# Lone edges joined one pair of tiles ahead, and seven groups for edge tiles, in a graph network kernel

### Which function is being tuned?

```python
h = jnp.maximum(_layernorm(x, axis=-1), 0.0)
out1 = jax.ops.segment_sum(edge_attr, col, num_segments=n)      # edge_attr: 200000 x 96
cnt = jax.ops.segment_sum(jnp.ones((edge_attr.shape[0], 1), edge_attr.dtype), col, num_segments=n)
out2 = jax.ops.segment_max(edge_attr, col, num_segments=n)
out2 = jnp.where(cnt > 0, out2, jnp.zeros_like(out2))
out3 = out1 / jnp.maximum(cnt, 1.0)
h = jnp.concatenate([h, out1, out2, out3, u[batch]], axis=1)
h2 = jax.nn.relu(h @ W1 + b1) @ W2 + b2                          # 1024 hidden, 256 out
x = x + (h2 + h)
...
x = x + _L1_gnn_ref(jnp.maximum(_layernorm(x, axis=-1), 0.0), edge_index, ...)
```

### Which lines change?

POOL's gathers of a pair now start once VectorE has joined the pair two before (a count of `mids`), and gather the four lone-edge rows first and the two rows of last pairs behind them; the index copies and lone-edge gathers of pairs 0 and 1 are issued ahead of the wait for the repaired chain heads. The eight joins leave `features` for `joined_edges`, which works on the pair after the next, between the copies of the two projected tiles; pairs 0 to 2 are joined ahead of their features. Both results stay in `mid`, so the product with `has` takes 192 columns instead of 96. In the edge stage FULL_AT is one group later, EDGES_AT seven groups behind it instead of five, and all that is placed relative to the last of them moves three groups.

```diff
@@ -713,8 +713,8 @@
 
             return -(-JB * (b + 1) // COUNTS) - 1
 
-        FULL_AT = {PAIR * counted_by(b) + 5: b for b in range(NBL)}
-        EDGES_AT = {g + 5: b for g, b in FULL_AT.items()}
+        FULL_AT = {PAIR * counted_by(b) + 6: b for b in range(NBL)}
+        EDGES_AT = {g + 7: b for g, b in FULL_AT.items()}
         END_AT = max(EDGES_AT)
         TURN_AT = -(-END_AT // PAIR)
         NODES_AT, BEGUN_AT, ITEMS_AT, ROW_AT = END_AT + 4, END_AT + 7, END_AT + 10, END_AT + 13
@@ -1367,27 +1367,42 @@
 
         @block.gpsimd
         def _(g):
-            def step(at, n):
-                if n is not None and n >= NS:
-                    return
-                if n is None or n >= 2:
-                    g.wait_ge(feat_ready, at.n - 1)
+            def numbers(at):
                 g.tensor_copy(idx[:, at.par, :, :], keep["gather"][:, :, bass.ds(at.n * 2, 2)]).then_inc(idx_ready, 1)
                 g.wait_ge(idx_ready, at.n + 1)
                 g.sem_inc(passed, 1)
+
+            def lone_edges(at):
+                for t in range(2):
+                    for i in range(2):
+                        g.indirect_dma_start(
+                            out=lone_ea[:, at.par, t, i, :], out_offset=None, in_=io["ea"],
+                            in_offset=bass.IndirectOffsetOnAxis(ap=idx[:, at.par, 1 + i, t:t + 1], axis=0),
+                        ).then_inc(agg_in[at.par], 16)
+
+            def last_pairs(at):
                 for t in range(2):
                     g.indirect_dma_start(
                         out=agg[:, at.par, t, :], out_offset=None, in_=dr["rows"],
                         in_offset=bass.IndirectOffsetOnAxis(ap=idx[:, at.par, 0, t:t + 1], axis=0),
                     ).then_inc(agg_in[at.par], 16)
-                    for i in range(2):
-                        g.indirect_dma_start(
-                            out=lone_ea[:, at.par, t, i, :], out_offset=None, in_=io["ea"],
-                            in_offset=bass.IndirectOffsetOnAxis(ap=idx[:, at.par, 1 + i, t:t + 1], axis=0),
-                        ).then_inc(agg_in[at.par], 16)
-
+
+            def step(at, n):
+                if n is not None and n >= NS:
+                    return
+                g.wait_ge(mids, at.n * 8 - 8)
+                numbers(at)
+                lone_edges(at)
+                last_pairs(at)
+
+            early = [At(0, n) for n in range(min(2, NS))]
+            for at in early:
+                numbers(at)
+                lone_edges(at)
             g.wait_ge(keep["fix_out"], 16)
-            all_steps(g, step, first=0)
+            for at in early:
+                last_pairs(at)
+            all_steps(g, step, first=2)
 
         @block.tensor
         def _(pe):
@@ -1570,31 +1585,37 @@
                 v.tensor_tensor(x1b[:, at.par, :, :], x1[:, at.par, :, :],
                                 g2b[:, :].unsqueeze(1).to_broadcast([P, 2, XF]), ALU.add).then_inc(x1b_ready, 1)
 
+            def joined_edges(at, n):
+
+                v.wait_ge(agg_in[at.par], at.half * 96 + 96)
+                if n is None or n >= 1:
+                    v.wait_ge(feat_ready, at.n)
+                lone = lambda i, j: keep["lone"][:, i, bass.ds(j, 1)]
+                kinds = ((ALU.mult, ALU.add), (ALU.add, ALU.max))
+                for t in range(2):
+                    for m, (op0, op1) in enumerate(kinds):
+                        v.scalar_tensor_tensor(out=mid[:, 0, t, m, :], in0=lone_ea[:, at.par, t, 0, :],
+                                               scalar=lone(2 * m, at.n * 2 + t), in1=agg[:, at.par, t, m * EF:(m + 1) * EF],
+                                               op0=op0, op1=op1).then_inc(mids, 1)
+                for t in range(2):
+                    for m, (op0, op1) in enumerate(kinds):
+                        v.wait_ge(mids, at.n * 8 + (2 * t + m + 1))
+                        v.scalar_tensor_tensor(out=mid[:, 1, t, m, :], in0=lone_ea[:, at.par, t, 1, :],
+                                               scalar=lone(2 * m + 1, at.n * 2 + t), in1=mid[:, 0, t, m, :],
+                                               op0=op0, op1=op1).then_inc(mids, 1)
+
             def features(at):
 
-                v.wait_ge(agg_in[at.par], at.half * 96 + 96)
-                lone = lambda i, j: keep["lone"][:, i, bass.ds(j, 1)]
+                v.wait_ge(mids, at.n * 8 + 8)
                 for t in range(2):
                     j = at.n * 2 + t
-                    for m, (op0, op1) in enumerate(((ALU.mult, ALU.add), (ALU.add, ALU.max))):
-                        v.scalar_tensor_tensor(out=mid[:, 0, t, m, :], in0=lone_ea[:, at.par, t, 0, :], scalar=lone(2 * m, j),
-                                               in1=agg[:, at.par, t, m * EF:(m + 1) * EF], op0=op0, op1=op1).then_inc(mids, 1)
-                for t in range(2):
-                    j = at.n * 2 + t
-                    for m, (op0, op1) in enumerate(((ALU.mult, ALU.add), (ALU.add, ALU.max))):
-                        v.wait_ge(mids, at.n * 8 + (2 * t + m + 1))
-                        to = feat[:, at.par, t, 0:EF] if m == 0 else mid[:, 1, t, 1, :]
-                        v.scalar_tensor_tensor(out=to, in0=lone_ea[:, at.par, t, 1, :], scalar=lone(2 * m + 1, j),
-                                               in1=mid[:, 0, t, m, :], op0=op0, op1=op1).then_inc(mids, 1)
-                for t in range(2):
-                    j = at.n * 2 + t
-                    v.wait_ge(mids, at.n * 8 + (2 * t + 6))
-                    v.tensor_scalar(feat[:, at.par, t, EF:2 * EF], mid[:, 1, t, 1, :],
+                    whole = mid[:, 1, t, :, :]
+                    v.tensor_scalar(feat[:, at.par, t, 0:2 * EF], whole.rearrange("p m f -> p (m f)"),
                                     has[:, bass.ds(j, 1)], None, ALU.mult)
-                    v.tensor_scalar(feat[:, at.par, t, 2 * EF:2 * P], feat[:, at.par, t, 0:EF - R],
+                    v.tensor_scalar(feat[:, at.par, t, 2 * EF:2 * P], whole[:, 0, 0:EF - R],
                                     inv[:, bass.ds(j, 1)], None, ALU.mult)
                     ins = v.tensor_scalar(feat[:, at.par, t, 2 * P:3 * P].rearrange("p (g r) -> p g r", g=4),
-                                          feat[:, at.par, t, EF - R:EF].unsqueeze(1).to_broadcast([P, 4, R]),
+                                          whole[:, 0, EF - R:EF].unsqueeze(1).to_broadcast([P, 4, R]),
                                           inv[:, bass.ds(j, 1)], None, ALU.mult)
                 ins.then_inc(feat_ready, 1)
 
@@ -1717,6 +1738,8 @@
                     add_first(at, 1)
                 if front:
                     inverse(nxt, 0)
+                    if n is not None and n <= 1:
+                        joined_edges(nxt, n + 1)
                     features(nxt)
                 if mlp:
                     add_first(at, 2)
@@ -1740,6 +1763,8 @@
                         v.tensor_copy(keep["als"][:, bass.ds(prev.n * 2 + t, 1), :].rearrange("p o h -> p (o h)"),
                                       pGo[:, XF:XF + H])
                         v.tensor_copy(grow[:, prev.par, t, :], pGo[:, 0:XF + H]).then_inc(go_copied, 1)
+                        if t == 0 and (n is None or n + 2 < NS):
+                            joined_edges(at.plus(2), None if n is None else n + 2)
                         if n is not None and t == 0:
                             item_part(n)
                             lists_copied(n)
```

### Where does the old version spend its time?

One profiled execution on the slowest core, in us unless ns is written; L12 is line 12 of the kernel. 1 busy time (PEld: TensorE's weight loads), 2 busy tenths in 40 slices (PEclk: granted clock), 3 DMA queues, 4 the chain that ended last, 5 costly groups with the idle time before them and its releaser, 6 DMA issues. The chain is left out here.

```text
span 7106.0 us, 84425 instructions
## 1 busy us (share of the span) xinstructions
PE 4609.6 (65%) x21954; PEld 3378.5 (48%) x21954; DVE 4250.0 (60%) x11584; ACT 2611.4 (37%) x7524; POOL 3827.3 (54%) x3877
## 2 busy tenths in 40 slices
PE   6776999996555555555555557466666666666663
PEld 5664777774444444444444445344444444444442
DVE  8888776665455555555555558555555555555557
ACT  7884222221444444444444445222222222222221
POOL 1344332223666666666666663566666666666661
PEclk8778999997777777777777778777777777777776
DMA  8888343333343443444344343433333443433336
GB/s 324 334 343 332 109 155 114 112 110 96 111 118 115 118 116 114 118 114 119 116 117 115 112 119 109 122 116 114 116 116 112 118 117 112 118 117 113 115 113 238
DMA packets 391575, 997.72 MB, mean 140 GB/s; under 512 B 106882, under 2 KB 199222, under 8 KB 378630
## 3 DMA queue, kind: packets, MB, share of 16 engines
q0 software_dynamic: 175200, 469.15, 24.0%
q1 hardware_dynamic: 206070, 471.33, 18.9%
q10 hardware_dynamic: 9904, 52.57, 1.8%
HBM read 804.75 MB, written 187.99 MB: 140 GB/s over the span
## 5 line engine op out<-in xcount | busy, mean ns | idle before, releaser
L247 POOL DMA_INDIRECT rows<-table_d,idx x3328 | 3211.9, 965 | 1894.0 <-issue 889.9
L290 PE MATMUL pG<-rows,onehot 128*128 128x264 f32 (+1 forms) x6656 | 2349.3, 500 | 343.6 <-issue 255.2
L489 DVE TENSOR_TENSOR acc<-acc,pG 128x264 f32 (+1 forms) x3328 | 1414.5, 425 | 1929.2 <-DMA rows_d<-begin_e 845.3
L290 PEld LDWEIGHTS pG<-rows,onehot 128*128 128x128 f32 x6656 | 1543.2, 248 | 947.2 <-issue 592.9
L350 ACT ACTIVATE onehot<-pQ 128x1024 f32<-128x1024 f32 (+1 forms) x512 | 442.4, 864 | 2230.6 <-DMA g2b<-in_g_b 1645.2
L357 ACT ACTIVATE rows<-rows 128x64 f32<-128x64 f32 (+1 forms) x4480 | 1251.8, 367 | 4.9 <-issue 0.6
L264 PE MATMUL pQ<-k_nrow,drow 128*128 128x128 bf16 x3328 | 327.2, 248 | 631.4 <-ACT onehot L350 630.8
L271 PE MATMUL pS<-adt,onehotT 128*128 x3328 | 296.3, 171 | 526.0 <-issue 519.9
L264 PEld LDWEIGHTS pQ<-k_nrow,drow 128*128 128x128 bf16 x3328 | 250.4, 111 | 650.9 <-ACT onehot L350 641.6
L945 PE MATMUL pH<-hT_pre,w1h 128*128 128x256 f32 x1568 | 463.4, 460 | 119.3 <-ACT hT_pre L805 105.0
L271 PEld LDWEIGHTS pS<-adt,onehotT 128*128 128x128 bf16 x3328 | 220.2, 97 | 559.8 <-issue 518.9
(11 more groups left out here) (324 smaller groups left out, 5262.7 us busy)
## 6 DMA issues: line engine op xcount, KB each, us to landing
onehotT<-drow_d SPq DMA_DIRECT2D x128, 832.0 KB
ea<-in_ea SPq DMA_DIRECT2D x98, 768.0 KB
rows_d<-run SPq DMA_DIRECT2D x97, 768.0 KB
rows<-table_d,idx POOLq DMA_INDIRECT x3328
pre_d<-pre ACTq DMA_DIRECT2D x49, 1024.0 KB
pre_in<-pre_d SPq DMA_DIRECT2D x49, 1024.0 KB
hrow_c<-table_d SPq DMA_DIRECT2D x98, 256.0 KB
tab<-tab_d SPq DMA_DIRECT2D x64, 260.0 KB
```

The costliest lines, as they stand in the source:

```text
L247: g.indirect_dma_start(out=rows[:, at.par, k, 0:XF + H], out_offset=None, in_=table, in_offset=bass.IndirectOffsetOnAxis(ap=idx[:, at.par, ...
L290: mm = pe.matmul(pG[(k + 2 * at.par) % 4][:, 0:W], onehot[:, k, :], rows[:, at.par, k, :], start=True, stop=True)
L489: v.tensor_tensor(to, to, pG[(k + 2 * at.par) % 4][:, 0:W], ALU.add).then_inc(added, 1)
```

### How fast was the old version?

| What | Value |
|---|---|
| Time, median of three (lowest to highest) | 7107.45 us (7106.6 to 7108.05) |
| Profiled execution: its time, its span | 7107.77 us, 7106.0 us |
| Busy over the span: TensorE, VectorE, ScalarE, POOL | 65%, 60%, 37%, 54% |
| Stretch 180 to 745 us: TensorE, VectorE, ScalarE busy; clock; DMA share | 406.81, 476.30, 390.93 of 565 us; 0.80; 0.86 |
| Stretch 940 to 1540 us (node steps): TensorE, VectorE, ScalarE busy; clock; DMA share | 562.29, 412.60, 143.26 of 600 us; 1.00; 0.37 |
| Node step: start of the sum of residual and second layer, and the next one | 1499.84, 1519.94 us |
| The next step: first join of lone edges, first product with `has` | 1526.03, 1527.87 us |

### What happened to the run time?

Change in run time: -0.47%.

The changed kernel takes 7087.44 us (median of 12 runs, 7052.05 to 7098.72) against 7108.13 us of the kernel before (12 runs, 7104.95 to 7116.04) on the same chips: a ratio of 0.9953, 95% interval 0.9936 to 0.9970. That is faster by 21 us, where 69 us were forecast. The median tells only half of it: the twelve runs fall into two groups, five from 7052 to 7058 us and seven from 7087 to 7099 us, with nothing between. The profiled execution (7052.35 us) belongs to the lower group; a second one, 7090.52 us, is of the upper group and stands under the experiments as "the changed kernel again".

What follows compares the result with a forecast made beforehand. TensorE was taken to bound the node stage's steady steps, VectorE the edge stage. Steps -41, node stage's start +6 and edge stage -34 sum to -69 us: 7038 us, 8 times in 10 between 7014 and 7064.

Steps and rivals of the forecast that it cites:

- forecast gain of 34 us in the edge stage: Edge stage: net -34 us, from 43 us of removed waits less what returns through late item gathers, DMA engines and ScalarE.
- VectorE sets the time in the edge stage: Edge stage: VectorE's waits for gathered edges (35.9 us) and ScalarE's counts (7.4 us) are covered, -43 us.
- ScalarE and the transfers give back 5 us: Edge stage: the DMA engines, 86% busy there, and ScalarE may return 5 us of the gain.
- The way to slower that it named: Transfers hold the edge stage, its 43 us only move, the steps gain nothing: 7131 us; chance of slower 0.02.
- POOL's item gathers come 4 us late: Edge stage's end: item gathers start about 19 us later against 18.5 us of slack; POOL's landing some 4 us late.
- The steps win 1.0 us each: Node stage: about 1.0 us won in 41 of 48 steps, -41 us.
- The three waits of TensorE for VectorE's features: Node steps: features' transposes (14.7 us), those sharing h1T's bank (18.6), second layer's start (9.2); 1.09 us a step should go.
- The few early steps with list work: Node stage: in some seven early steps list work already fills the idle stretch, so no gain was counted.
- The start of the node stage loses 6 us: Node stage's start: the first pair's last gather comes tenth instead of sixth, +6 us.

Runs made afterwards that it cites:

- the changed kernel again: The changed kernel run once more with no edit, for a second trace: 7090.52 us.

### Why the prediction missed: the direction held, its two largest terms did not

**The main cause.** The forecast gain of 34 us in the edge stage is there in some runs and not in others, and most runs are of the second kind: of twelve runs of the changed kernel five took 7052 to 7058 us (the lower group) and seven 7087 to 7099 us (the upper group, which holds the median). With the edge stage's part of the change alone, seven of ten runs took 7096 to 7104 us and three 7062 to 7067 us, against 7108.76 us before. VectorE entered the node stage at 690.8 us in the kernel before, at 648.9 us in the changed kernel's trace of 7050.6 us, and at 686.3 us in its trace of 7088.7 us; the stages behind differ by less than a microsecond between those two. That 37.5 us is, to 3 us, the distance of the two groups' medians. What takes the gain away in the upper group is a loop of ScalarE and TensorE, slowed by TensorE's clock.

**VectorE sets the time in the edge stage, so 43 us of its waits go.** This step failed. The waits were real and they went, but in most runs they were not what held the stage back. ScalarE and TensorE go round a loop for each pair of node tiles (statistics, turn, product, eviction, three counts). With the clock granted at 0.75 of 2.4 GHz, that is half of the time at the lower level of 1.2 GHz, the loop takes 13.65 us in the kernel before and in the upper group alike, and VectorE must wait for it somewhere: for counts and gathered edges before (43.3 us, and 21.6 us for ScalarE's roots), for the roots after (58.8 us). Where the clock is granted at 0.91, the loop takes 12.5 us, and then the whole 42 us come out. With half of the product's matmuls left out of that loop, a pair took 12.5 us although the clock was granted at 0.75, and all four runs took 7047 to 7053 us: TensorE's time in that loop is what parts the groups. The prediction let ScalarE and the transfers give back 5 us; in the upper group nearly all of it came back, and the node stage began 4.5 us earlier. The way to slower that it named, waits that only move because the transfers hold the stage, was close in effect but not in cause: the transfers moved 341 GB/s in the upper group and 374 in the lower, so the stage could carry more of them.

In a stretch of the edge stage (150 to 440 us) of the upper group TensorE is busy 221 of 290 us, ScalarE 258, VectorE 255, and the kernel before is alike to a microsecond; no busy share singled out the loop, but the pace of ScalarE's evictions, the same 54.6 us for four pairs over and over, pointed to it. Why the clock takes the one course or the other in the same kernel was not settled. The kernel before was no faster in runs of a higher mean clock: of 19 runs, eight had a mean clock of 0.779 to 0.782 over the whole run and took 7099 to 7112 us, eleven had 0.784 to 0.788 and took 7106 to 7116 us. That its waits for gathered edges held the stage in the latter is likely but not shown, as none of them was traced.

**POOL's item gathers come 4 us late.** Too high: the gathers that fetch the items of the lists became the last to arrive, but the gather of the chain heads followed the chain's end by 5.9 us instead of 5.5.

**The steps win 1.0 us each, 41 us in all.** The three waits of TensorE for VectorE's features went, as forecast, but the term was about twice too large: 19.8 us came out from the first sum of the second layer to the attention's first gather, because a new wait came in. The first step at the end that no gather accompanies took 18.39 us, 1.66 less than the 20.05 of before (where a step without gathers took 20.0). The few early steps with list work won too (19.75 us in the mean of the first 17, from 20.27), where I had counted nothing for seven of them.

**What I left out is what the moved gathers run into.** They wait for the joins now, which come late in a step, so they no longer run from the middle to the end of a step but across the start of the next. There the signal that TensorE's first hidden product is done reaches VectorE 1.4 us late, every addition behind it is late, ScalarE's rows of `h1` are late with them, and TensorE waits 1.46 us for these before it can turn them; 19.80 us a step remain, a gain of 0.25. The semaphore's update itself is late, on record at 1492.45 us for a product that ended at 1490.99 by the profile's modelled end, while the next product's came on time; so VectorE was not slow to take it. A further wait that moves POOL's gathers back toward the middle of the step brought 18.87 us a step and, in like runs, 7011 to 7014 us in place of 7052 to 7058. POOL's own rows look too short to reach that addition: in the step shown the last gather is on record from 1490.10 to 1491.05 us, and VectorE's addition began at 1492.47. The Trainium skill says under "Perfetto Trace Analysis", section "DMA Instruction — SWDGE (GPSIMD)", that the recorded end of such an instruction is the writing of its descriptors and not the end of the data's movement; this trace agrees, with the pair's landings on record until 1492.68 us. So a gather's overlap with other work is to be read to its landing.

**The start of the node stage loses 6 us.** It lost 4.6: 48.0 us from the node stage's start to the first sum of the second layer, from 43.4; VectorE's wait for the first gathers grew from 1.3 to 6.3 us.

Together, in the lower group: -41.9 in the edge stage, +4.6 at the node stage's start, -19.8 in its steps and their end, and +1.7 behind it: the 55.4 us by which the two profiled spans differ (7106.0 and 7050.6). In the upper group the same terms are -4.5, +4.4, -19.6 and +2.4: 17.3 us (7106.0 and 7088.7).

### What carries over to other kernels?

Before a wait is priced at its full length, look who would be waited for next: if another engine's loop keeps an exact pace through the stage, the wait is only where the others' slack is spent. Where a loop holds TensorE at a clock that changes, judge by several runs and a trace of each group, not by one. When a transfer's trigger is moved, list which signals of other engines will fall into its new place, up to its landing.

### What did the runs show that I had not expected?

- The same program took two courses: a granted clock of 0.91 and 0.75 in the same stretch (150 to 440 us), and 7052 to 7058 or 7087 to 7099 us in all. The kernel before, with the same matmuls, stayed at 7099 to 7116 us in 19 runs, whether its mean clock was near 0.78 or near 0.787.
- A signal from TensorE to VectorE that falls among the last indirect gathers of a pair can come 1.4 to 2.4 us late, until about 2.3 us after the last gather's start, while the next one, 1.7 us later, is on time. It did so in the steady steps of the changed kernel, not in the steps without gathers, and not in the kernel before, where a signal fell in the same place. Changing the order of the gathers, or the count that POOL waits for, did not remove it; how it comes about is open.
